# A transformer block on eight cores: the second tile of x requested by ScalarE's queue instead of the sync engine's

## The chip, the cores and the metric

One Trainium2 chip, eight cores, each with its own part of the rows of x and all of the weights; there is no exchange between cores. The metric is the device time of one execution in microseconds, which the slowest of the cores sets.

## The reference

The input x has 2 x 1024 rows of 512. What is computed, cut to its core:

```
xn = layernorm(x)                                  # over the 512 columns, no gain or bias
q, k, v = xn @ Wq + bq, xn @ Wk + bk, xn @ Wv + bv # 32 heads of 16 for q, 8 for k and v, repeated 4 times
scores = softmax(q k^T / 4)                        # 16 x 16 for each row: between the dims of a head
out = x + scores v + ffn(xn)
ffn: g = xn @ w1', u = xn @ w3', y = (silu(g) * u) @ w2'   # inner width 1792, 128 x 128 blocks scaled
```

All is fp32. The weights of the feed-forward part come with a scale for each 128 x 128 block, and biases and scales are small arrays of their own.

## The kernel before

Each core has 256 rows of x: two tiles of 128 rows, tile 0 and tile 1, kept in `acc`. The kernel is written with one program for each engine, whose order is the order of the code; engines meet only by semaphores.

To keep fp32 accuracy, operands are split into a high and a low part (`_hi`, `_lo`), and each product is three matmuls. TensorE starts with warm-up matmuls (line 208) and a matmul that spreads the scale row over the partitions (L224); then it transposes the normalised x (L218), does the gate and up matmuls of block 0 in an order of their own (L270, with a matmul that spreads the biases, L233, between them), and goes through the other 13 blocks of the inner width: gate and up (L285), down (L300), and for block 3 also queries, keys and values.

The start, with which this change deals, is serial. VectorE waits for tile 0 (`x_in[0]`), takes its statistics (L543, L545) and the negated mean (L547); waits for tile 1 (`x_in[1]`) and does the same (L549, L551); ScalarE takes the roots of both variances (L352); VectorE does a Newton step (L553 to L561) for both tiles at once and normalises tile 1 in two halves (L567), ScalarE tile 0 (L363). Then come the transposes, and on VectorE the scaling of the gate weights of block 0 (L588), their cast to the high part (L572), and the up weights (L588). GpSimd makes the high and low part of the biases when they have landed (L504, L507), and after them the low parts of the weights (L514, L519, L486).

Transfers come from two queues. The sync engine asks for both tiles of x (L184), then for weights in the order of their use, 13.6 MB in all, and at the end stores the result. ScalarE, before its own first work, asks for three small ones: `touched` (L430, 1 KB that nobody uses; only its landing is waited for, at the very end), the scale row (L432, when GpSimd has cleared its place) and the biases (L434, the same). Behind them on ScalarE stand a table load and an activation that does no more than bring in its table (L436).

Of the kernel before, what the change touches and what calls it, by code (L numbers as in the profile page):

```python
# [19 lines left out]
def fused_block(nc: bass.Bass, x, scales, biases, wq, wkv_all, w_all, out):  # L20
    T, E = x.shape
    NBLK, _, MATS, _ = w_all.shape
    KB = E // P
    TILES = T // P
# [32 lines left out]
    x_tiles = x.rearrange("(t p) e -> t p e", p=P)  # L57
# [13 lines left out]
    with ExitStack() as ctx:  # L71
        def sb(name, shape, dt=F32):
            return ctx.enter_context(nc.sbuf_tensor(name, shape, dt))
# [4 lines left out]
        def sem(name):  # L78
            return ctx.enter_context(nc.semaphore(name))

        acc = sb("acc", [P, TILES, E])
# [58 lines left out]
        x_in = [sem(f"x_in{t}") for t in range(TILES)]  # L140
# [34 lines left out]
        @block.sync  # L175
        def _(sp):
            def load_gate_up(n):
                sp.dma_start(w_raw[:, n, GATE:UP + 1], w_all[n, :, GATE:UP + 1]).then_inc(gu_in[n], 16)

            def load_down(n):  # L180
                sp.dma_start(w_raw[:, n, DOWN], w_all[n, :, DOWN]).then_inc(dn_in[n], 16)

            for t in range(TILES):
                sp.dma_start(acc[:, t], x_tiles[t]).then_inc(x_in[t], 16)  # L184
            sp.dma_start(w_raw[:, 0, GATE], w_all[0, :, GATE]).then_inc(gu_in[0], 16)
            sp.dma_start(w_raw[:, 0, UP], w_all[0, :, UP]).then_inc(up0_in, 16)
            load_gate_up(1)
            load_gate_up(2)
            load_down(0)
            load_gate_up(3)  # L190
            load_down(1)
            sp.dma_start(wkv[:], wkv_all).then_inc(wkv_in, 16)
            sp.dma_start(wq_raw[:], wq).then_inc(wq_in, 16)
            for n in range(4, NBLK):
                load_gate_up(n)
                load_down(n - 2)
            load_down(LAST - 1)
            load_down(LAST)
            for i, (t, cols, _) in enumerate(OUT_PIECES):
                sp.wait_ge(acc_done, i + 1)  # L200
                sp.dma_start(out_tiles[t][:, cols], acc[:, t, cols]).then_inc(stored, 16)
            sp.wait_ge(stored, 16 * len(OUT_PIECES))
# [146 lines left out]
        def _(act):  # L349
# [77 lines left out]
                nc.scalar.copy(h_hi[:, n % H_RING], ps_u[:, n % 2, 0:T]).then_inc(hhi_done, 1)  # L427


            act.dma_start(touched[:], w_all[0, 0:16, GATE, 0:16]).then_inc(touched_in, 16)  # L430
            act.wait_ge(row_cleared, 1)
            act.dma_start(scale_row[0:1, :], scales).then_inc(scales_in, 16)  # L432
# [349 lines left out]
```

## Time and profile before

| | us |
|---|---|
| median of 3 runs | 80.42 (80.36 to 80.88) |
| the profiled execution, its own time | 80.16 |
| its span on the slowest core (core 1) | 78.1 |
| spans of the eight cores | 77.4 to 78.1 |

The span runs from the first to the last instruction of a core; the execution's time has some 2 us more around it. Times of the profile are microseconds from the span's start. Busy times are those of each engine: PE is TensorE, PEld its weight loads, DVE VectorE, ACT ScalarE, POOL GpSimd, SP the sync engine; a name with q behind it (SPq, ACTq) is the engine's sequencer, which also issues transfers. The granted clock is TensorE's, as a share of full speed.

| engine | busy share of the span |
|---|---|
| TensorE | 92% |
| VectorE | 83% |
| GpSimd | 75% |
| ScalarE | 68% |

### The profile page before, as it was taken

What the parts mean: (1) busy time and instruction counts of PE and PEld (TensorE: products, weight loads), DVE (VectorE), ACT (ScalarE), POOL (GpSimd) and SP (SyncE); (2) the same over time, 40 slices, a digit from 0 to 9 for tenths busy, and PEclk for the clock granted to TensorE, in tenths of its full rate; (3) what the DMA queues carried; (4) which work ended last, traced back from release to release, by engine and by line L of the source; (5) the groups of instructions that cost most, each with busy time, mean ns of one, the idle gap of its engine ahead of it and who ended that gap; (6) DMA issues with size and microseconds to landing.
All of it is one profiled execution on the core that took longest, in us unless ns stands there. A gap on an engine that the chain in (4) does not pass through costs nothing.

```text
span 78.1 us, 1381 instructions; the slowest of 8 cores (77.4 to 78.1 us)
## 1 busy us (share of the span) xinstructions
PE 72.1 (92%) x476; PEld 64.4 (82%) x476; DVE 64.8 (83%) x87; ACT 52.8 (68%) x114; POOL 58.7 (75%) x45
## 2 busy tenths in 40 slices
PE   3996599999999997999999999999999999999950
PEld 1351579999898996999898989999998989898840
DVE  1188999972779991899999999889999999998660
ACT  0855499988121199987959595999982989992000
POOL 6106196999999059999796969969499999999000
PEclk9999999999999999999999999999999999999999
DMA  1889999999999999999999300000000000000034
GB/s 12 240 210 298 324 312 321 294 340 335 327 354 355 320 342 330 340 337 340 345 320 258 118 0 0 0 0 0 8 0 0 0 0 0 0 0 0 8 127 142
DMA packets 5272, 13.77 MB, mean 176 GB/s; under 512 B 621, under 2 KB 914, under 8 KB 5138
## 3 DMA queue, kind: packets, MB, share of 16 engines
q1 hardware_dynamic: 5184, 13.63, 54.1%
q10 hardware_dynamic: 82, 0.06, 0.4%
q8 instruction: 4, 0.07, 0.3%
q14 instruction: 2, 0.02, 0.1%
HBM read 13.16 MB, written 0.52 MB: 175 GB/s over the span
## 4 chain that ended last, share of the span: by engine, by line
PE 68%; DVE 12%; issue 5%; ACT 4%; DMA 4%; POOL 3%; DVEq 0%
PE ps_u L285 22%; PE ps_g L285 21%; PE ps_y L300 20%; DMA acc<-x 4%; POOL gu_lo L486 3%; DVE wq_sum L617 3%; PE ps_u L270 2%; DVE w_raw L594 2%; DVE w_raw L588 2%; ACT gu_hi L389 1%; PE ps_g L270 1%; PE ps_scale L300 1%; PE ps_kv L300 1%; DVE stats L543 1%; ACT wqkv_hi L371 1%
## 5 line engine op out<-in xcount | busy, mean ns | idle before, releaser
L486 POOL TENSOR_TENSOR gu_lo<-w_raw,gu_hi 128x1024 fp32r<-128x1024 f32 x10 | 24.7, 2466 | 2.8 <-ACT gu_hi L389 2.8
L491 POOL TENSOR_TENSOR dn_lo<-w_raw,dn_hi 128x512 fp32r<-128x512 f32 x14 | 19.3, 1386 | 3.5 <-ACT dn_hi L406 3.4
L389 ACT CAST gu_hi<-w_raw 128x1024 fp32r<-128x1024 f32 x10 | 10.5, 1048 | 5.4 <-DVE w_raw L594 5.4
L594 DVE TENSOR_TENSOR w_raw<-w_raw,ps_scale 128x1024 f32<-128x1024 f32 x10 | 12.0, 1211 | 0.0
L396 ACT ACTIVATE w_raw<-w_raw,scale 128x128 f32<-128x128 f32 x36 | 11.6, 400 | 0.0
L300 PE MATMUL ps_y<-dn_hi,h_hi 128*128 128x512 f32 x26 | 10.3, 395 | 0.0
L300 PE MATMUL ps_y<-dn_hi,h_lo 128*128 128x512 f32 x26 | 10.3, 395 | 0.0
L300 PE MATMUL ps_y<-dn_lo,h_hi 128*128 128x512 f32 x26 | 10.1, 389 | 0.0
L519 POOL TENSOR_TENSOR gu_lo<-w_raw,gu_hi 128x512 fp32r<-128x512 f32 x7 | 8.9, 1297 | 0.6 <-ACT gu_hi L383 0.6
L285 PE MATMUL ps_g<-xT_hi,gu_lo 128*128 128x256 f32 x52 | 8.5, 285 | 0.4 <-POOL gu_lo L486 0.4
L406 ACT CAST dn_hi<-w_raw 128x512 fp32r<-128x512 f32 x14 | 8.6, 622 | 0.3
L285 PEld LDWEIGHTS ps_g<-xT_hi,gu_hi 128*128 128x128 f32 x52 | 7.8, 189 | 0.8
L285 PE MATMUL ps_u<-xT_hi,gu_lo 128*128 128x256 f32 x52 | 8.4, 283 | 0.0
L285 PE MATMUL ps_u<-xT_lo,gu_hi 128*128 128x256 f32 x52 | 8.4, 283 | 0.0
L285 PE MATMUL ps_u<-xT_hi,gu_hi 128*128 128x256 f32 x52 | 8.3, 283 | 0.0
L285 PE MATMUL ps_g<-xT_lo,gu_hi 128*128 128x256 f32 x52 | 8.3, 283 | 0.0
L285 PE MATMUL ps_g<-xT_hi,gu_hi 128*128 128x256 f32 x52 | 8.3, 282 | 0.0
L421 ACT ACTIVATE gate<-ps_g 128x256 f32<-128x256 f32 x14 | 5.4, 382 | 3.4 <-PE ps_g L285 3.2
L285 PEld LDWEIGHTS ps_g<-xT_hi,gu_lo 128*128 128x128 f32 x52 | 7.1, 191 | 0.6 <-POOL gu_lo L486 0.6
L285 PEld LDWEIGHTS ps_u<-xT_hi,gu_lo 128*128 128x128 f32 x52 | 7.2, 192 | 0.0
L285 PEld LDWEIGHTS ps_g<-xT_lo,gu_hi 128*128 128x128 f32 x52 | 7.2, 192 | 0.0
L285 PEld LDWEIGHTS ps_u<-xT_lo,gu_hi 128*128 128x128 f32 x52 | 7.2, 192 | 0.0
(121 smaller groups left out, 142.6 us busy)
## 6 DMA issues: line engine op xcount, KB each, us to landing
w_raw<-w_all SPq DMA_DIRECT2D x13, 512.0 KB, 15.3
w_raw<-w_all SPq DMA_DIRECT2D x16, 256.0 KB, 14.4
wq_raw<-wq SPq DMA_DIRECT2D x1, 1024.0 KB, 12.8
acc<-x SPq DMA_DIRECT2D x2, 256.0 KB, 3.0
wkv<-wkv_all SPq DMA_DIRECT2D x1, 512.0 KB, 10.2
out<-acc SPq DMA_DIRECT2D x1, 256.0 KB, 2.3
out<-acc SPq DMA_DIRECT2D x2, 128.0 KB, 2.1
bias_raw<-biases ACTq DMA_DIRECT2D x1, 54.0 KB
```

The costliest lines, as they stand in the source:

```text
L270: last = pe.matmul(ps_m[:, 0, 0:T], w[:, 0, m, kb * P:(kb + 1) * P], xt[:, kb, :], start=first and kb == 0, stop=final and kb == KB - 1)
L285: last = pe.matmul(ps_m[:, n % 2, 0:T], w[:, n % GU_RING, m, kb * P:(kb + 1) * P], xt[:, kb, :], start=(i == 0), stop=(i == len(parts) - 1))
L300: last = pe.matmul(to, h[:, t * P:(t + 1) * P], w[:, cols], start=first and i == 0, stop=final and i == 2)
L389: nc.scalar.copy(gu_hi[:, n % GU_RING], w_raw[:, n, GATE:UP + 1]).then_inc(gu_hi_done, 1)
L396: last = nc.scalar.mul(w, w, scale[:, n, s:s + 1])
L406: nc.scalar.copy(dn_hi[:, n % DN_RING], w_raw[:, n, DOWN]).then_inc(dn_hi_done, 1)
L421: nc.scalar.activation(gate[:, n % H_RING], ps_g[:, n % 2, 0:T], ACT.Silu).then_inc(silu_done, 1)
L486: nc.gpsimd.tensor_tensor(gu_lo[:, n % GU_RING], w_raw[:, n, GATE:UP + 1], gu_hi[:, n % GU_RING].bitcast(F32), ALU.subtract).then_inc(gu_l ...
L491: nc.gpsimd.tensor_tensor(dn_lo[:, n % DN_RING], w_raw[:, n, DOWN], dn_hi[:, n % DN_RING].bitcast(F32), ALU.subtract).then_inc(dn_lo_done, 1)
L519: nc.gpsimd.tensor_tensor(gu_lo[:, n, m], w_raw[:, n, m], gu_hi[:, n, m].bitcast(F32), ALU.subtract).then_inc(gu_lo_done, 1)
L594: nc.vector.tensor_tensor(w, w, scale_operand(scale_ps[:, n], 0, 2 * KB), ALU.mult).then_inc(gu_scaled, 1)
L617: nc.vector.tensor_reduce(wq_sum[:], wq_raw[:].rearrange("p kb (n r) -> p kb n r", r=REP), AX.X, ALU.add).then_inc(wq_summed, 1)
```

## The change

The sync engine's loop over the two tiles of x becomes one request, for tile 0. The request for tile 1, with the same destination and the same semaphore, is now ScalarE's first instruction, ahead of `touched`. Line numbers below that place are one lower in the changed kernel up to this line, and the same behind it.

```diff
@@ -180,8 +180,7 @@
             def load_down(n):
                 sp.dma_start(w_raw[:, n, DOWN], w_all[n, :, DOWN]).then_inc(dn_in[n], 16)
 
-            for t in range(TILES):
-                sp.dma_start(acc[:, t], x_tiles[t]).then_inc(x_in[t], 16)
+            sp.dma_start(acc[:, 0], x_tiles[0]).then_inc(x_in[0], 16)
             sp.dma_start(w_raw[:, 0, GATE], w_all[0, :, GATE]).then_inc(gu_in[0], 16)
             sp.dma_start(w_raw[:, 0, UP], w_all[0, :, UP]).then_inc(up0_in, 16)
             load_gate_up(1)
@@ -427,6 +426,7 @@
                 nc.scalar.copy(h_hi[:, n % H_RING], ps_u[:, n % 2, 0:T]).then_inc(hhi_done, 1)
 
 
+            act.dma_start(acc[:, 1], x_tiles[1]).then_inc(x_in[1], 16)
             act.dma_start(touched[:], w_all[0, 0:16, GATE, 0:16]).then_inc(touched_in, 16)
             act.wait_ge(row_cleared, 1)
             act.dma_start(scale_row[0:1, :], scales).then_inc(scales_in, 16)
```

The start of ScalarE's program in the changed kernel (`acc<-x` is tile 1, `bias_raw` the biases, `warm` the activation for its table):

```order
L347 UNCONDITIONAL_BRANCH
L429 DMA acc<-x 128x512
L430 DMA touched<-w_all 16x16
L432 DMA scale_row<-scales 1x168
L434 DMA bias_raw<-biases 36x384
L436 ACT_TABLE_LOAD
L436 ACTIVATE warm<-eps 128x1
L356 ACTIVATE xn<-acc,less_mean 128x512
```

One request stands ahead of the three that were there; all else on ScalarE follows in the order of before. The start of the sync engine's program in the changed kernel (`w_raw<-w_all 128x512` is first the gate, then the up matrix of block 0):

```order
L175 UNCONDITIONAL_BRANCH
L183 DMA acc<-x 128x512
L184 DMA w_raw<-w_all 128x512
L185 DMA w_raw<-w_all 128x512
L178 DMA w_raw<-w_all 128x1024 x2
```

The gate matrix is now the second request and not the third, and everything behind it stands one place further ahead.

## Rows read from the trace of the kernel before

**Rows 1.** The page's first line, and busy time of each engine with its share.
```profile
span 78.1 us, 1381 instructions; the slowest of 8 cores (77.4 to 78.1 us)
PE 72.1 (92%) x476; PEld 64.4 (82%) x476; DVE 64.8 (83%) x87; ACT 52.8 (68%) x114; POOL 58.7 (75%) x45
```

**Rows 2.** Spans and granted clock of cores 1 and 6.
```profile
core 1: 78.1 us, clock 0.998
...
core 6: 77.4 us, clock 1.000
```

**Rows 3.** Chain of waits of core 1: start us, length us, what.
```profile
0.81 2.80 DMA acc<-x
...
3.63 0.71 DVE stats L543
...
4.73 0.61 DVE stats L549
...
6.50 0.41 DVE rstd L561
...
6.98 1.06 issue
...
9.07 0.43 DVE gu_hi L572
...
10.80 0.74 PE ps_u L270 x4
...
28.15 2.42 POOL gu_lo L486
...
75.34 0.42 DVE acc L738
```

**Rows 4.** Instructions in order of time, core 6, TensorE, 10 to 11 us.
```profile
10.11 0.74 PE L270 MATMUL ps_u<-xT_hi,gu_hi 128*128 128x256 f32 x4
```

**Rows 5.** The transfers of x on core 1: issue, and time to landing.
```profile
L184 SPq DMA_DIRECT2D acc<-x x2: 383/403/423, 0.8 to 1.2; - x2
...
DMA to landing us min/median/max: 2.8/3.0/3.3
```

**Rows 6.** Stretches of core 1; the last columns are clock, DMA share, GB/s.
```profile
0.00:2.40 2.40, 1.14 (x3) 0.43 (x4) 0.27 (x1) 0.19 (x1) 1.50 (x10) 1.00 0.26 22
2.40:3.10 0.70, 0.70 (x3) 0.30 (x2) 0.00 (x0) 0.70 (x1) 0.00 (x0) 1.00 0.81 300
3.10:4.00 0.90, 0.90 (x4) 0.30 (x2) 0.37 (x1) 0.69 (x2) 0.00 (x0) 1.00 0.93 290
```

**Rows 7.** The transfers of x on core 0: time to landing.
```profile
DMA to landing us min/median/max: 3.0/3.3/3.6
```

**Rows 8.** Instructions in order of time, core 1, ScalarE and its queue, to 4 us.
```profile
0.80 0.42 ACTq L430 DMA_DIRECT2D touched<-w_all  x1
...
1.87 0.31 ACTq L434 DMA_DIRECT2D bias_raw<-biases  x1
...
3.51 0.29 ACT L436 ACTIVATE warm<-eps 128x1 f32<-128x1 f32 x1
```

**Rows 9.** Instructions in order of time, core 1, GpSimd and VectorE, 6 to 9 us.
```profile
6.39 0.51 POOL L504 CAST bias_parts<-bias_raw 128x384 fp32r<-128x384 f32 x1 [4.21 <-DMA bias_raw<-biases]
...
6.94 1.50 DVE L567 TENSOR_SCALAR xn<-acc,mean_var,rstd 128x256 f32<-128x256 f32 x2
6.98 0.98 POOL L507 TENSOR_TENSOR bias_parts<-bias_raw,bias_parts 4x384 fp32r<-4x384 f32 x1
```

**Rows 10.** The same on core 7, 6 to 9 us.
```profile
6.91 0.92 DVE L567 TENSOR_SCALAR xn<-acc,mean_var,rstd 128x256 f32<-128x256 f32 x2
...
7.16 0.53 POOL L504 CAST bias_parts<-bias_raw 128x384 fp32r<-128x384 f32 x1 [4.98 <-DMA bias_raw<-biases]
...
8.46 0.59 DVE L572 CAST gu_hi<-w_raw 128x512 fp32r<-128x512 f32 x1
```

**Rows 11.** Waits of core 5 for transfers of weights.
```profile
DVE w_raw L588 <- DMA w_raw<-w_all: 0.2, 1, 0.2
```

## The prediction

> **What bounds the kernel now.** I read the spans of the eight cores first, then the chain of waits of the slowest, then the transfers' landings and the rates in the first microseconds.
>
> The profiled execution took 80.16 us; its span is 78.1 us on the slowest core, with TensorE busy for 92% of it [rows 1]. The granted clock is 0.998 and 1.000 on the two cores shown, the full one (2.4 GHz) of its two levels, so nothing is to be had there [rows 2]. The chain of core 1 has two parts [rows 3]. Until 10.80 us it is a serial start: the first tile of x lands at 3.61 (issue at 0.81 and 2.80), VectorE takes statistics of tile 0 and then of tile 1, the reciprocal root follows, then the normalised x, and the first weights. From 10.80 on it is almost only matmuls to the last addition at 75.34. The one long stretch off TensorE in the middle (it ends in the split at 28.15) hangs on matmuls before it by its own wait for a product, so it moves with them. So whatever the start gains or loses passes to the end. Core 6 bears this out: its first up matmuls start at 10.11 [rows 4] against 10.80 on core 1, 0.69 us earlier, and its span is 77.4 against 78.1, 0.7 shorter.
>
> So the question is only what the change does to the start, and there to whichever event is waited for last.
>
> **Who waits for the second tile.** Its request is the second of two on the sync engine, at 1.2 us, and the two took 2.8 and 3.3 us to land [rows 5]; the chain gives 2.80 to tile 0, so tile 1 landed at about 1.25 + 3.3 = 4.55. VectorE comes to it at 4.73, when the negated mean of tile 0 is done [rows 3]: about 0.2 us later. On core 0 the longer landing is 3.6 us [rows 7], so about 4.85, and that core's statistics of tile 1 start without a gap too. The second tile is thus just in time, and asking for it earlier is worth **nothing by itself**, while tile 0, which everything waits for, gives its time straight to the chain.
>
> **The change, part by part.**
>
> 1. *Tile 1 goes out beside tile 0.* Both have 256 KB, and both are cut over the same 16 DMA engines. In the trace they land one behind the other, 4.55 - 3.61 = 0.94 us apart. The windows say why: 22 GB/s on average up to 2.4 us, then 300 and 290 GB/s [rows 6]. 0.70 us at 300 GB/s and what came before make about 263 KB by 3.1 us, just one tile; 0.9 us more at 290 make 524 KB by 4.0, just two. Each lands some 0.5 us behind its last byte. So tile 0 lands early because its bytes go first. If the two are served in turn, tile 0 has its last byte when nearly 512 KB have moved. The price lies between 0 (its bytes still go first) and +0.94 us (it lands when tile 1 did). A gain is excluded but for a few hundredths: nothing big stood ahead of it, only a 1 KB transfer whose request now moves behind. I take **+0.7 us**: near the upper end, less about half of the 0.43 us by which tile 1's request is now earlier, since the pair as a whole can end sooner by that. Tile 1, landing with it at about 4.3, stays ahead of its use at 4.73 + 0.7.
>
> The Trainium skill (DMA: Bandwidth & Descriptors, "Issuing engines are not separate DMA queues") says that transfers of all issuing engines run on the same 16 DMA engines and interleave, and that several issuers save only issue time. The row on the landings agrees so far as one tile's bytes cost the other 0.94 us. From the same page's fit for another kind of issuer (2.0 us and bytes over 436 GB/s) an estimate for a second 256 KB would be 0.6 us; the sum by it would be 0.1 us lower.
>
> 2. *The sync engine asks for weights earlier.* Each of its requests costs 0.42 us of issue [rows 5], so gate weights of block 0 are asked for at about 1.25 instead of 1.7. Of eight cores only core 5 ever waited for weights at the start, for 0.2 us [rows 11], and it is not the slowest. On the other side, these bytes now reach the DMA engines while tile 1 is still moving. Both 0; the cover is the statistics and normalisation on VectorE.
>
> 3. *ScalarE issues one transfer more.* Its three small requests (0.80 to 2.2 us), the table load and the warming activation, which ended at 3.80, all move by 0.42 us [rows 8]. The activation then ends at 4.2; the next work on ScalarE waits for the mean at 4.73, itself later now. 0, with 0.5 us of cover, 1.2 with the delay of part 1. The scale row is needed by the spreading matmul, behind ten warm-up matmuls; it has its slack too as long as it does not land over a microsecond later.
>
> 4. *The biases land later, and that matters through GpSimd.* Two GpSimd operations on the biases start when they land: on core 1 at 6.39 (0.51 us) and 6.98 (0.98 us). The second lies exactly over the pause of 1.06 us in VectorE's normalisation (6.98 to 8.04) [rows 3], whose two halves took 1.50 us together [rows 9]; on core 7, where the biases came 0.8 us later, the two took 0.92 us, 0.58 less, and the cast of the gate weights behind them 0.59 [rows 10] where core 1's took 0.43 [rows 3]. So what a core loses here goes by where the pair falls on its VectorE, and the slowest core is one that it hits in full. With the request 0.42 later and 256 KB ahead of it in its queue, the biases should land 0.4 to 1.0 us later, and the chain they collide with is 0.7 later: the relative place moves by -0.3 to +0.3. I take **0**, with the ends -0.6 (core 1 becomes like core 7) and +0.4 (the 0.98 of the second operation strikes the cast too, which on core 7 lost 0.16, and the matmul on the biases has to wait).
>
> Sum: 80.16 + 0.7 = 80.86 for the profiled execution. The median of the runs, 80.42, is 0.26 above that execution, so **81.1 us**, +0.8%.
>
> **The rivals.** About 1% (0.8 us) is what a measurement of this kernel can tell from no change.
>
> *A queue's whole share goes in one turn, the sync engine's first.* Each DMA engine has only 8 rows of 2 KB of tile 0. If it takes all of one queue's before it turns to the other, and the sync engine's requests go first, tile 0 lands as now and the time is 80.4. For it: the trace does not show two large transfers from two queues at all. Against: ScalarE's request starts at 0.80, the sync engine's at 0.81 [rows 3, 8], so ScalarE could as well be first on some engines, and tile 0 needs all 16. Turned round (ScalarE first throughout) it gives +0.94 and 81.4, inside my range. The Trainium skill (DMA: Bandwidth & Descriptors, "Queues, rings and completion order") does say that an engine drains a packet, typically 9 to 17 descriptors, of one ring before it switches to another. Chance 0.18.
>
> *Faster, by the biases.* If they land more than about 0.7 us later against the chain, GpSimd's second operation starts after the normalisation is through, and core 1 loses its 1.06 us pause but for what it meets further down (on core 7 still 0.16 at the cast). With tile 0 unmoved this is 80.42 - 0.6 = 79.8; with tile 0 at +0.7 it makes 80.5. For it: the biases are queued behind 256 KB that were not there. Against: the slowest of eight cores counts, so all would have to leave the bad stretch together, while VectorE's chain moves by the same 0.7. Chance of ending under 80.0: 0.10.
>
> *Clearly slower.* Tile 0 takes the full 0.94, and the biases or the scale row, behind tile 1 in ScalarE's queue and beside the weights, come later than 8 us: then the second GpSimd operation hits the gate weights' cast, the bias matmul waits for it, and GpSimd's first split starts late. 0.94 and 0.4 to 0.8: 81.8 to 82.2. It decides from a landing of the biases past about 8.3 us. Chance 0.14.
>
> The forecast itself, tile 0 delayed by 0.5 to 0.94 with collisions about as now, 80.8 to 81.5, has the remaining 0.58.
>
> **How the numbers follow.** Within 1% (79.6 to 81.2) lie the first rival, most of the second, and some two thirds of the forecast: 0.18 + 0.04 + 0.40 = 0.62. Slower by over 1%: the other third of the forecast and the third rival, 0.18 + 0.14 = 0.32. Faster by over 1%: 0.06. For 8 in 10, the range runs from 80.1 (below the first rival, half of the second) to 81.8 (the lower edge of the third).
>
> **What would show it.** The landing of tile 0 in the chain of waits: 3.5 us and not 2.8 after issue. The statistics of tile 1 start right behind the negated mean, as now. The first up matmuls at about 11.5 us and the span near 78.8. The biases' landing moves to 6.8 to 7.4 on core 1, with a pause of about 1 us still in VectorE on the slowest core. The forecast is wrong if tile 0 lands at 3.6 as before; if it lands late and the end doesn't move by the same amount, the collision with GpSimd took the place of my zero, and if the chain shows VectorE waiting for tile 1, the two transfers were not shared evenly.

## The result: 3% slower, and the profile after

The changed kernel took 83.07 us (median of 4 runs, 82.85 to 83.39) against 80.65 (80.36 to 80.96) for the kernel before beside it. The ratio is 1.0319, with a 95% interval of 1.023 to 1.0409. The forecast was 81.1 us with a range up to 81.8: right in its direction, and more than three times too small in size (+0.7 us against +2.4). In some executions of any version the cores of one die (0 to 3 or 4 to 7) show a lower clock and take longer: ratios with an interval leave these out, those without one are quotients of the medians of all runs (with the one undisturbed run that each of them has, changed_again would be 1.033, hold_blocks 1.035, half_tile 1.010 and after_warm 1.023).

The eight cores of the changed kernel, with span and granted clock:

```profile
core 0: 80.2 us, clock 0.974
core 1: 78.3 us, clock 0.998
core 2: 77.6 us, clock 1.000
core 3: 79.8 us, clock 0.979
core 4: 78.1 us, clock 1.000
core 5: 81.0 us, clock 0.958
core 6: 79.9 us, clock 0.977
core 7: 77.5 us, clock 1.000
```

Before, all eight lay between 77.4 and 78.1 [rows 1]. Now they fall into two groups: cores 1, 2, 4 and 7 are where they were, and cores 0, 3, 5 and 6 take 1.7 to 3.2 us more and have lost clock. Each of the pairs 0-1, 2-3, 4-5 and 6-7 has one core in either group. The page of the slowest, core 5:

```profile
span 81.0 us, 1381 instructions; the slowest of 8 cores (77.5 to 81.0 us)
...
PE 74.3 (92%) x476; PEld 66.4 (82%) x476; DVE 63.5 (78%) x87; ACT 53.1 (66%) x114; POOL 58.7 (73%) x45
...
PEclk9999855599999999999999999999999999999999
...
acc<-x ACTq DMA_DIRECT2D x1, 256.0 KB, 5.7
acc<-x SPq DMA_DIRECT2D x1, 256.0 KB, 5.4
```

TensorE is busy for 74.3 us and not 72.1 [rows 1], with the same 476 instructions: the same work at a lower clock. The PEclk line has it between the fifth and the eighth of 40 slices (2 us each), so from about 8 to 16 us. And both tiles land 5.4 and 5.7 us after their issue, where 2.8 and 3.3 stood before [rows 5]. The chain of waits of core 5 (start, length, what), which answers to [rows 3]:

```profile
0.81 5.45 DMA acc<-x
6.28 0.70 DVE stats L543
7.37 0.61 DVE stats L549
...
9.34 0.42 DVE xn L567
9.90 1.09 PE ps_y L217 x4
10.99 0.85 PE ps_u L217 x4
...
13.64 0.85 PE ps_u L269 x4
...
78.42 0.42 DVE acc L738
```

Set against core 1, the slowest before: tile 0 is in at 6.26 and not 3.61, 2.65 us later; the up matmuls of block 0 start at 13.64 and not 10.80, 2.84 later; the last addition at 78.42 and not 75.34, 3.08 later. Nearly the whole loss is made before the first up matmul. VectorE does not wait for tile 1 here: its statistics (7.37) follow those of tile 0. Of the eight cores only core 6 waits for tile 1, for 0.2 us.

**How tile 0 comes in.** The times at which each of the 16 DMA engines reports its share of tile 0, from the semaphore's events in the trace (first, and last five):

```
before, core 5: 3.08 ... 3.38 3.41 3.44 3.49 3.49
after,  core 1: 3.49 ... 3.83 3.86 3.86 3.89 3.89
after,  core 7: 3.53 ... 3.82 3.84 4.12 4.12 4.14
after,  core 3: 4.00 ... 4.57 4.60 5.91 5.92 5.95
after,  core 5: 3.92 ... 4.55 4.67 5.08 5.11 6.25
```

On core 1 tile 0 is complete 0.3 us later than its 3.61 of before. On the bad cores shares straggle: on 3 and 5 thirteen of the sixteen are in by 4.7, the last at 5.95 and 6.25; on core 6 twelve by 4.22, the last at 5.16; on core 0 nine by 4.20 and the other seven between 4.84 and 5.72. Tile 1's last share comes 0.2 to 0.3 us behind tile 0's on six cores (core 1: 4.12, core 5: 6.51), 0.7 behind on core 2 and 1.3 on core 6. What the engines do in these stretches on core 5 and then on core 1 of the changed kernel (the last three columns are granted clock, DMA share and GB/s):

```profile
1.80:2.40 0.60, 0.60 (x3) 0.16 (x2) 0.00 (x0) 0.00 (x0) 0.38 (x2) 1.00 0.02 3
2.40:4.60 2.20, 2.20 (x6) 0.76 (x5) 0.00 (x0) 1.58 (x2) 0.00 (x0) 1.00 0.99 283
4.80:5.40 0.60, 0.60 (x3) 0.00 (x0) 0.00 (x0) 0.00 (x0) 0.00 (x0) 1.00 0.33 58
5.40:6.20 0.80, 0.30 (x1) 0.00 (x0) 0.00 (x0) 0.00 (x0) 0.00 (x0) 1.00 0.91 296
...
10.20:13.60 3.40, 3.40 (x14) 2.83 (x13) 3.37 (x7) 2.41 (x5) 2.81 (x3) 0.50 0.95 281
```

```profile
1.80:2.40 0.60, 0.60 (x3) 0.16 (x2) 0.00 (x0) 0.00 (x0) 0.38 (x2) 1.00 0.98 177
9.90:13.60 3.70, 2.42 (x17) 2.21 (x18) 3.24 (x6) 3.08 (x6) 3.62 (x4) 1.00 0.97 303
```

Core 5 is behind from its first bytes: 3 GB/s up to 2.40 us, where core 1 has 177. It is so in every pair: in this stretch the four late cores move 3 to 58 GB/s, the four others 106 to 177.

By 4.60 some 620 KB have moved on core 5, more than both tiles (524 KB), so weights were served ahead of what is left of tile 0 (the first share of the gate matrix is reported at 4.97). Then the rate falls to 58 GB/s for more than half a microsecond. Packets that are on their way then take long: of those of 2 KB that began between 4.2 and 5.1 us, some took 0.5 to 1.2 us, most of the others 0.08, and the one of 1.2 us (4.71 to 5.93) was of tile 1. That dip is not new. Core 1 of the kernel before has it too:

```profile
4.80:5.20 0.40, 0.40 (x3) 0.13 (x1) 0.40 (x1) 0.40 (x1) 0.00 (x0) 1.00 0.88 142
5.20:5.60 0.40, 0.40 (x3) 0.31 (x2) 0.33 (x3) 0.30 (x2) 0.00 (x0) 1.00 0.15 31
```

There both tiles had landed (3.61 and 4.49) before the dip, and it met only the biases and weights that nobody waited for yet. With tile 0's last shares pushed to its edge, the serial start stands behind it. On core 0 of the changed kernel the dip is shallow (139 GB/s at the least, in 5.20 to 5.60), and tile 0 was still not in before 5.72: there the account is weakest.

**What the late tile brings with it.** Waits of core 5 up to 20 us:

```profile
POOL bias_parts L504 <- DMA bias_raw<-biases: 7.5, 1, 7.5
DVE stats L543 <- DMA acc<-x: 5.1, 1, 5.1
...
PE ps_y L217 <- DVE xn L567: 2.0, 1, 2.0
...
PEld ps_scale L223 <- DMA scale_row<-scales: 1.7, 1, 1.7
```

TensorE has warmed up by 7.91, waits 2.0 us for the normalised x, and comes back at half the clock: the 10.20:13.60 stretch has 0.50, with TensorE busy throughout, where core 1 at full clock was busy for 2.42 of 3.7 us. The four transposes take 1.09 us where core 1 takes 0.63. GpSimd starts on the biases at 9.64 (6.39 on core 1 before, [rows 9]). GpSimd and VectorE on core 5:

```profile
9.34 0.95 DVE L567 TENSOR_SCALAR xn<-acc,mean_var,rstd 128x256 f32<-128x256 f32 x2
...
9.64 0.51 POOL L504 CAST bias_parts<-bias_raw 128x384 fp32r<-128x384 f32 x1 [7.46 <-DMA bias_raw<-biases]
...
10.24 0.99 POOL L507 TENSOR_TENSOR bias_parts<-bias_raw,bias_parts 4x384 fp32r<-4x384 f32 x1
```

The normalisation costs 0.95 here, not the 1.50 of [rows 9], and not the 0.73 that it has undisturbed on core 1 now. So on core 5 the collision is not the loss, and the matmul on the biases (13.11 there) waits for nothing. On core 1 of the changed kernel the late biases show in another place, on TensorE:

```profile
7.55 0.63 PE L217 MATMUL ps_y<-ident,xn 128*128 128x128 f32 x4 [0.36 <-DVE xn L567]
...
10.73 0.44 PE L232 MATMUL ps_kv<-bias_parts,ones_r 128*128 128x384 f32 x1 [0.88 <-POOL bias_parts L507]
11.01 0.63 PE L269 MATMUL ps_u<-xT_hi,gu_hi 128*128 128x256 f32 x4
```

The normalisation is free of GpSimd there, so the transposes start at 7.55 though tile 0 came 0.3 us later; but the matmul on the biases then waits 0.88 us for them, and the up matmuls start at 11.01, 0.2 later than before [rows 3].

### The profile page after: what moved, and what is told of

Read it like the earlier page. It is cut to its first block, busy times and chain, and to the rows that moved or that the text cites. A ratio compares the mean times of both kernels' runs of the same rounds, so it can differ in the third digit from the quotient of the medians.

```text
span 81.0 us, 1381 instructions; the slowest of 8 cores (77.5 to 81.0 us)
## 1 busy us (share of the span) xinstructions
PE 74.3 (92%) x476; PEld 66.4 (82%) x476; DVE 63.5 (78%) x87; ACT 53.1 (66%) x114; POOL 58.7 (73%) x45
## 4 chain that ended last, share of the span: by engine, by line
PE 85%; DMA 7%; DVE 4%; issue 1%; ACT 0%
PE ps_u L284 23%; PE ps_g L284 23%; PE ps_y L299 22%; DMA acc<-x 7%; PE ps_g L269 4%; PE ps_kv L245 3%; PE ps_g L245 3%; PE ps_u L269 2%; PE ps_y L217 1%; PE ps_u L217 1%; PE ps_scale L299 1%; PE ps_kv L299 1%; DVE stats L543 1%; DVE stats L549 1%; DVE xn L567 1%
## 5 line engine op out<-in xcount | busy, mean ns | idle before, releaser
L606 DVE TENSOR_TENSOR ps_u<-gate,ps_u 128x256 f32<-128x256 f32 x14 | 5.9, 421 | 3.1 <-PE ps_u L269 1.6
L284 PEld LDWEIGHTS ps_u<-xT_hi,gu_hi 128*128 128x128 f32 x52 | 7.2, 192 | 0.0
```

Of the source, the lines that this page charges most:

```text
L284: last = pe.matmul(ps_m[:, n % 2, 0:T], w[:, n % GU_RING, m, kb * P:(kb + 1) * P], xt[:, kb, :], start=(i == 0), stop=(i == len(parts) - 1))
L606: nc.vector.tensor_tensor(up, gate[:, n % H_RING], up, ALU.mult).then_inc(prod_done, 1)
```

## The experiments

The theory after the result (A): with the weights queued right behind it, tile 0 runs into the dip on half of the cores; the idle TensorE then loses its clock. Rivals: (B) it is ScalarE's first transfer, when it is large, that does the harm; (C) only the bytes ahead of tile 0 count, so the two tiles' sharing is the whole loss; (D) the lost clock is most of it; (E) the late biases are. The experiments ran on other chips of the same kind, where TensorE's granted clock was 0.81 on most cores from some 17 to 21 us on (0.85 as a mean), so that the kernel before takes 86.4 us and more there. Only ratios to the kernel before on the same chip are compared. A ratio without an interval is good to perhaps a percent, and a difference between ratios of two chips has the errors of both.

### The changed kernel again

No edit; label changed_again.

> The changed kernel itself, unedited, on a chip whose granted clock was 0.85 of full speed from about 20 us on in the last runs, for the others to be compared with. Theory A (tile 0 shares, and on some cores its last share falls into the pause of the DMA engines that comes while the sync engine's weights are queued): ratio to the kernel before 1.03, tile 0 landing at 3.9 to 4.3 us on about half of the cores and at 5.2 to 6.4 on the others. Theory D (the loss comes mostly from the granted clock after TensorE stood idle): the same landings, but a smaller ratio than 1.02 where the clock is low anyway.

90.17 against 86.95 us, some 1.037: the loss is no smaller on a chip whose clock is low later on, against what D expected. Tile 0's statistics start at 6.33, 6.25, 6.08 and 6.57 on cores 0, 2, 5 and 7 and at the usual 4 us on the others: again one core of each pair, but not the same ones. In the profiles of after_warm and hold_blocks below it is cores 1, 3, 4, 7 and 1, 3, 5, 7.

### ScalarE's request second in its queue

```diff
-            act.dma_start(acc[:, 1], x_tiles[1]).then_inc(x_in[1], 16)
             act.dma_start(touched[:], w_all[0, 0:16, GATE, 0:16]).then_inc(touched_in, 16)
+            act.dma_start(acc[:, 1], x_tiles[1]).then_inc(x_in[1], 16)
```

> The changed kernel with ScalarE's two first requests exchanged: the 1 KB transfer `touched` first (0.8 us), tile 1 second (about 1.25 us, when the sync engine asked for it before). Theory A (sharing and pause): tile 0 lost its place because two queues share the DMA engines from the start, and its last share then ran into a pause of the DMA engines at 4.3 to 5.5 us that is there in the kernel before as well. Here tile 0 has a head start of 0.43 us, so it is delayed by about half: landing of tile 0 at 3.9 to 4.3 on most cores, some core still caught in the pause; 81 to 82.5 us. Theory B (the first transfer of ScalarE's queue is what is slow if it is large): all of the loss goes, 80.4 us. Theory C (only the bytes ahead count, there is no pause): 80.8 us.

x1_after_touched: ratio 1.0537 (1.0429 to 1.0646). The expectation missed: tile 0 was not delayed at all (3.4 to 4.0 on all cores); tile 1, issued 0.43 us later, landed at 6.4 to 8.8. VectorE on core 2, with the wait before each in brackets:

```profile
3.74 0.69 DVE L543 BATCH_NORM_STATS2 stats<-acc 128x6 f32<-128x512 f32 x1 [2.54 <-DMA acc<-x]
...
8.78 0.69 DVE L549 BATCH_NORM_STATS2 stats<-acc 128x6 f32<-128x512 f32 x1 [3.94 <-DMA acc<-x]
```

So 0.43 us decide who gets the engines. B falls, and so does C with its 80.8: with a 1 KB transfer first on ScalarE the loss is larger, not gone. Asked for at the same time as the first weights (1.24 and 1.23 us), a tile loses to what the sync engine has queued.

### ScalarE's request last

```diff
             act.dma_start(bias_raw[0:BIAS_LO + REP, :], biases).then_inc(bias_in, 16)
+            act.dma_start(acc[:, 1], x_tiles[1]).then_inc(x_in[1], 16)
```

(and taken out of its first place)

> The changed kernel with tile 1 as ScalarE's last request, behind the biases (about 2.2 us), so 1.4 us behind tile 0. Tile 0 lands as before the change (3.6). Tile 1 now shares with the weights that the sync engine asked for from 1.25 us on, lands at 5 us or later and is waited for by VectorE, which comes to it at 4.7; on some cores it meets the pause. Theory A: 81.5 to 83 us, with the wait on tile 1 and not on tile 0. Theory B: no large first transfer, so 80.5 us.

act_last: 1.0695 (1.0626 to 1.0764), far more than the 1 to 3% expected. Issued at 2.2, tile 1 landed between 8.8 and 11.0 us: 256 KB took up to 8.8 us beside the weights of the sync engine.

### Half of tile 1 from each queue

```diff
             sp.dma_start(acc[:, 0], x_tiles[0]).then_inc(x_in[0], 16)
+            sp.dma_start(acc[64:128, 1], x_tiles[1][64:128]).then_inc(x_in[1], 16)
...
-            act.dma_start(acc[:, 1], x_tiles[1]).then_inc(x_in[1], 16)
+            act.dma_start(acc[0:64, 1], x_tiles[1][0:64]).then_inc(x_in[1], 16)
```

(VectorE then waits for 32 on `x_in[1]`)

> A dose of the change: ScalarE asks first for 64 of the 128 rows of tile 1 (128 KB), the sync engine for tile 0 and then for the other 64 rows. Theory A (sharing, then the pause for what is late): tile 0 has at most 128 KB of others among its bytes, so it lands up to 0.45 us later, at 3.9 to 4.2, ahead of the pause on nearly every core; 80.8 to 81.5 us. Theory B (the first large transfer of ScalarE's queue disturbs): as slow as the change, 83 us.

half_tile: 88.15 us (86.88 to 89.61) against 86.77, about 1.016, without an interval, since the runs scatter. Tile 0's statistics started at 3.67 to 4.49, and VectorE waited for tile 1 on two cores, 0.6 and 1.0 us. With less in the way of tile 0 the harm seems to be less; it is no gain either.

### The gate matrix from ScalarE's queue instead

```diff
-            sp.dma_start(w_raw[:, 0, GATE], w_all[0, :, GATE]).then_inc(gu_in[0], 16)
...
+            act.dma_start(w_raw[:, 0, GATE], w_all[0, :, GATE]).then_inc(gu_in[0], 16)
             act.dma_start(touched[:], w_all[0, 0:16, GATE, 0:16]).then_inc(touched_in, 16)
```

(in the kernel before)

> The kernel before, both tiles of x on the sync engine, but the gate matrix of block 0 (256 KB) requested by ScalarE as its first transfer instead of by the sync engine. Theory A: tile 0 shares the DMA engines with it as with tile 1, and tile 1 comes later still and falls into the pause: tile 0 at 4.0 to 6 us, tile 1 later, 83 us or more. Theory B: as slow too, 83 us. A rival in which the two tiles of x disturb each other (neighbouring rows of one tensor): about 80.4 us.

gate_on_act: 1.053 (1.0474 to 1.0586). Tile 0 came in at 4.05 to 6.2, on one core of each pair late, tile 1 at 5.9 to 7.7. So it need not be a tile of x: 256 KB of weights on the second queue at the start do it too.

### One queue, tile 1 first

```diff
-            for t in range(TILES):
+            for t in (1, 0):
```

(in the kernel before)

> The kernel before with the sync engine's two requests for x exchanged: tile 1 first, tile 0 second, both in one queue. Tile 0 then lands after just 256 KB more, without any second large queue. Theory A: landing of tile 0 at 4.5 us on every core, just ahead of the pause, about 0.9 later than before; 81.2 to 81.6 us, and none of the cores at 5.4 us after issue. Theory B: the same. Theory C (bytes ahead only): the same 0.94, 81.4 us; if this is as slow as the changed kernel (83 us), then two queues have nothing to do with it.

one_queue_swapped: 1.0232 (1.0195 to 1.0269). Tile 0 lands where tile 1 did, its statistics start at 4.35 to 4.75 on seven cores, some 0.8 us later than before, and 0.8 us is 0.9%. The other 1.4% are more than the delay, and neither A nor C had them. On one core (6) a single share of tile 0 was late, 5.82 behind fifteen by 4.51. And on cores 0, 1, 4, 6 and 7 the clock fell. Core 0:

```profile
7.00:9.00 2.00, 0.10 (x1) 0.13 (x2) 1.90 (x5) 0.91 (x2) 1.49 (x2) 1.00 1.01 352
9.00:12.00 3.00, 3.00 (x13) 2.42 (x13) 2.91 (x7) 1.81 (x4) 1.32 (x2) 0.51 0.98 287
```

TensorE had been idle for nearly all of 7 to 9 us, then the granted clock is 0.51. Idle time alone does not tell: cores 3 and 5 of the same execution were idle for 2.56 and 2.46 us before the transposes and kept 1.00.

### The same two kernels with longer warm-up

```diff
-WARM_UP, WARM_UP_MORE = 10, 4
+WARM_UP, WARM_UP_MORE = 10, 10
```

The kernel before, with this edit:

> The control for the runs with more warm-up: the kernel before with ten instead of four warm-up matmuls behind the matmul on the scales. In the kernel before the granted clock does not fall at the start, so the theory that warm-up only heals the fall of the clock gives the same time as before, or up to 0.3% more where the transposes are held up by it (they start at 7.2 to 8.3 us, the warm-up may run to 8.3). If warm-up itself is worth something here, the gain of the changed kernel with more warm-up was not about the change.

before_warm: 0.998 (0.9946 to 1.0014): the longer warm-up alone does nothing. The swapped order with it:

> Tile 0 as the second transfer of the sync engine's queue, with ten warm-up matmuls. Without them it had cost 2.3%, with tile 0 only 0.7 to 0.9 us later than before and TensorE at half clock for a stretch on half of the cores. Theory A (landing passes to the end one to one, the clock adds on top): 0.8 to 1.0 us, ratio 1.009 to 1.014. If the warm-up changes nothing: 1.023, and the clock was not what doubled the loss.

swapped_warm: 1.0099 (1.0048 to 1.0151), against 1.0232. In the profiled execution tile 0's statistics start at 4.28 to 4.82 and no stretch up to 16 us has a lower clock; it is the fastest of the ten (86.99 us, median 87.98), and in some of the others a few cores show a lower mean clock (0.83). So 0.7 to 0.9 us more on tile 0's landing cost 1.0%, 0.4 to 1.3 us, of one size with the delay; the longer warm-up took back the other 1.3%, and what it changes in the profiles is the clock. The changed kernel with it:

> The changed kernel with ten instead of four warm-up matmuls behind the matmul on the scales, 2.6 us more of work on TensorE while it waits for the transposes. It leaves the transfers alone. If the half clock that the slow cores of the changed kernel show from about 10 to 14 us is part of the loss, it goes: the granted clock near 1.0 and the time lower by 0.5 to 1.0 us than the changed kernel, 82.2 us. If the clock is no part of it (the work behind hides it), 83.1.

after_warm: 88.72 against 86.77, about 1.022, with tile 0 late as ever (up to 6.4) and a granted clock of 1.00 in all three stretches from 5.5 to 15 us on every core. So about 1 to 1.5% of the 3.2 to 3.7% was clock, and D falls as the main cause.

### Weights held until tile 0 is in

```diff
             sp.dma_start(acc[:, 0], x_tiles[0]).then_inc(x_in[0], 16)
+            sp.wait_ge(x_in[0], 16)
             sp.dma_start(w_raw[:, 0, GATE], w_all[0, :, GATE]).then_inc(gu_in[0], 16)
```

> The changed kernel, but the sync engine waits for the landing of tile 0 before it asks for any weights. The weights come some 3 us late, so the end is late for certain (84 to 86 us); what counts is the landing of tile 0. Theory A with the pause brought about by the amount that is queued: with only 512 KB asked for, tile 0 lands at 3.9 to 4.3 us on all cores, none caught. If the pause comes at a fixed time or has another cause, some cores still see tile 0 past 5 us. Theory B: tile 0 past 5 us on about half of the cores.

hold_weights: 1.0122 (1.0084 to 1.0159), from two executions. The expectation was off both ways: the held weights did not make the end late, and tile 0 is not in by 4.3 everywhere; its statistics start at 4.1 to 5.2. One core of each pair is still 0.4 to 1.0 us behind the other, but none has stragglers: on the slowest, core 7, its shares come steadily (4.69 4.76 4.87 4.91 5.13) and the biases by 5.8. Tile 1 still shares with tile 0 here, so sharing (C) is not the whole: what the queued weights did is 2% of the 3.2% (2.5 of the 3.7), with about a percent of error, as the two ratios come from different chips. The kernel before with the same wait, as a control for what the hold itself costs:

> The kernel before, but the sync engine waits for the landing of tile 0 (3.6 us) before it asks for any weights; both tiles in its own queue. The changed kernel with that hold had cost 1.2% only. Theory A: the hold takes away the pause, so the biases land by 5 us and nothing straggles; what is left of the cost is the weights' 2 us delay: the gate matrix lands at about 6.5 to 7.5, VectorE comes to it at 7.5 to 8.4. 0 to +0.6%, so 0.6 to 1.2% of the 1.2% were the sharing. If the hold itself costs 1.2% or more here, then sharing cost nothing once the weights were held, and the whole loss of the change is the weights' competition with the two tiles.

before_hold: 0.9975 (0.9934 to 1.0016): nothing. And the hold placed behind the gate and up matrices of block 0, so that only the rest waits:

> The changed kernel, but behind tile 0, gate and up of block 0 (256 KB each) the sync engine waits for tile 0 before it asks for the 512 KB transfers of the next blocks. At most 1 MB is asked for at the start. Theory A with the pause brought about by the amount that is queued: fewer cores catch it; tile 0 at 3.9 to 5.1 us on all cores as with all weights held, ratio 1.01 to 1.02. If the pause needs only the first two matrices, tile 0 straggles past 5.2 us as in the changed kernel, ratio 1.03.

hold_blocks: 89.86 against 86.95, about 1.033: as without a hold, tile 0 at 5.7 to 6.5 on one core of each pair. The first 512 KB of weights are enough to do it. The last step, weights held and longer warm-up together:

> The changed kernel with the weights held until tile 0 has landed, and ten warm-up matmuls: both suspects (the weights' run-ahead, the clock) taken out, sharing of the two tiles alone left. Tile 0 lands at 4.1 to 5.1 us. Theory A: ratio 1.005 to 1.012, what sharing costs by itself. If it is 1.02 or more, something else of the change is still in it.

changed_hold_warm: 1.0042 (0.9992 to 1.0092), tile 0's statistics at 3.9 to 4.8. Core 5, tile 0 and TensorE behind it:

```profile
4.78 0.69 DVE L544 BATCH_NORM_STATS2 stats<-acc 128x6 f32<-128x512 f32 x1 [3.58 <-DMA acc<-x]
```

```profile
9.00:12.00 3.00, 2.61 (x19) 2.00 (x18) 2.40 (x5) 2.78 (x4) 2.19 (x2) 1.00 0.81 265
```

Two tiles that go out together are worth 0.35 us by themselves, if anything. The interval holds 1; against the two controls (0.9975 and 0.998, if they add) it could be up to 0.9%.

### The collision with the biases, by itself

```diff
             pool.wait_ge(bias_in, 16)
+            pool.wait_ge(xn_dve_done, 2)
...
             pool.wait_ge(bias_hi_done, 1)
+            pool.wait_ge(gate0_hi_done, 1)
```

(in the kernel before: GpSimd's two operations on the biases wait for the normalisation and for the cast of the gate weights)

> The kernel before, with the first GpSimd operation on the biases held until VectorE has normalised x, and the second until the cast of the gate weights is done. It tests the fourth part of the prediction: that GpSimd's operations on the biases, where they overlap VectorE's small operations and its normalisation, cost the slowest core up to 1 us. If so the pause in VectorE before the normalisation goes on every core, the first up matmuls start 5.6 us behind the landing of tile 0 and not 6.5, and the time falls by 0.5 to 0.9 us, to 79.7. If the lock between the two engines costs nothing at the end, or the biases become the bound for the matmuls, 80.4 or more.

bias_placed: 0.9963 (0.9935 to 0.999). GpSimd and TensorE on core 1:

```profile
7.58 0.51 POOL L505 CAST bias_parts<-bias_raw 128x384 fp32r<-128x384 f32 x1 [5.41 <-DVE xn L569]
8.63 1.01 POOL L509 TENSOR_TENSOR bias_parts<-bias_raw,bias_parts 4x384 fp32r<-4x384 f32 x1 [0.54 <-DVE gu_hi L574]
```

```profile
9.97 0.63 PE L270 MATMUL ps_u<-xT_hi,gu_hi 128*128 128x256 f32 x4
```

The collision is gone: up matmuls at 9.97, 6.36 us after tile 0's statistics start at 3.61, where they took 7.17 (3.63 to 10.80). Yet of these 0.8 us on core 1 only 0.3 reach the end, less than the 0.5 to 0.9 expected. E is too small to explain the loss: the whole collision, removed from the kernel before, is worth 0.4%, and on core 5 of the changed kernel no matmul waits for the biases. With the hold added:

> A version meant to be better than both kernels: the kernel before, the weights held until tile 0 has landed (no cost by itself: 0.9975), and GpSimd's two operations on the biases placed behind the normalisation and behind the cast of the gate weights (0.9963 by itself). If the two gains add: 0.993 to 0.995. If the hold had gained only since it moved the biases' landing away from VectorE's normalisation, the second edit takes the same gain: 0.996.

hold_bias: 0.9973 (0.9929 to 1.0017). The two don't add up. bias_placed is the fastest version of the study; its interval ends at 0.999, so it beats the kernel before by a hair.

## Why the prediction was wrong, point by point

- **"Asking for tile 1 earlier is worth nothing by itself; tile 0 gives its time straight to the chain."** Right in the main. In the changed kernel VectorE waits for tile 1 on one core of eight, for 0.2 us, and one_queue_swapped with the long warm-up gives 0.9 us of end (0.4 to 1.3) for 0.7 to 0.9 us of landing. Where the clock falls, the end loses more than the landing does.
- **Step 1, tile 0 at +0.7 us, ends 0 and +0.94.** Mis-sized on both groups of cores. On the four good ones tile 0's statistics start at 3.92 to 4.24, where these cores had 3.63 to 4.07: +0.2 to +0.3 each. On core 1 the pair is complete at 4.12 where it was 4.49, sooner by one issue less a bit, and tile 0 lands 0.23 ahead of that; on the other three it is complete only 0.05 to 0.2 us sooner. There spans are within 0.2 us of before. On the other four it landed 1.5 to 2.8 us later, past the upper end, which was taken from where tile 1 had landed. That bound held only for two tiles sharing with each other, and forgot who else was in the queue. The Trainium skill (DMA: Bandwidth & Descriptors, "Issuing engines are not separate DMA queues") says that what several engines issue interleaves on the same DMA engines, and that only issue time is saved; the trace agrees with both: on six of eight cores the last shares of the two tiles come 0.2 to 0.3 us apart, and the pair is done at most 0.37 us sooner, where one issue takes 0.42 [rows 5].
- **Step 2, weights asked for earlier: 0.** This is the step that failed. It noted that the weights now reach the DMA engines while x is still moving, and priced it from who waits for weights, not from what they take from x. Holding them until tile 0 is in takes the ratio from 1.0319 to 1.0122, with before_hold (0.9975) as the control that the hold gives nothing by itself. That is some 1.6 us, the largest term, where the prediction had 0.
- **The clock.** The first part said that nothing was to be had there, and the sum has no term for a loss. It has one: idle for about 2 us before the transposes, TensorE comes back at 0.50 on core 5 and stays so until 16 us; the other three late cores have 3.4 us of it each. By the warm-up pairs it is 1.3% in one_queue_swapped, 0.8% with the weights held, and 1 to 1.5% in the changed kernel. In the kernel before, TensorE already stood idle ahead of the transposes, for 1.16 us on core 1, 1.47 on core 6 and 2.29 on core 4, with the clock at 1.00; a later tile adds to that wait, and the prediction did not look at it. How long an idle stretch costs the clock does not come out of these runs: 2.29 us kept it there, 1.99 lost it on core 5 of the changed kernel.
- **Steps 3 and 4, the small transfers later by 0.4 to 1.0 us.** Mis-sized: GpSimd starts on the biases at 7.8 to 9.8 us (before 4.7 to 7.3; on core 1 they land 2.7 us later, at 8.97), the scale row at up to 6.5, and TensorE waits 0.8 us for it on core 5 (its weight load 1.7). The zero for the end came out near the truth on core 1, but as a difference: VectorE's pause is gone, as the end -0.6 had it, and the bias matmul waits 0.88 us, as the end +0.4 had it. And what the collision costs in the kernel before is 0.4% (bias_placed).
- **The rivals.** "A queue's whole share in one turn" fell: the last shares of both tiles come 0.2 to 0.3 us apart on six cores, and tile 0 lands later than before on all eight. "Faster by the biases" fell: they came far later than its 0.7 us, and on core 1 the pause did go, but its gain ended in TensorE's wait for the same biases. "Clearly slower" had the right side and the wrong mechanism: it asked for the biases past 8.3 us, which came true on five of eight cores, one of them core 1 (9.10), whose span is 78.3 with it and was 78.1 without.

The runs make a ladder: 1.0319 as changed, 1.0122 with the weights held, 1.0042 with the warm-up as well. So the weights in the way are 2.0%, the clock that is lost even without them 0.8%, sharing alone 0.4%, each with an error of 0.5 to 1 points, and from three chips. Taken in the other order, the warm-up first, the clock gives 1 to 1.5% and the weights 1.8%: part of what the weights cost is clock, since it is the late tile that leaves TensorE idle.

**What stays open.** Why it is one core of each pair. The pattern stands in five profiles at its full size (after, changed_again, after_warm, hold_blocks, gate_on_act) and in hold_weights at less, with the late member changing, and no run here keeps one member of a pair quiet. What the traces do show: in all six the late member is the one whose first 2 KB packet of x or weights starts later, at 2.01 to 2.55 us where its partner's starts at 1.78 to 2.00; and its recording begins only some 12 us before its first instruction, its partner's earlier, in most pairs by 0.1 ms or more. In the kernel before, the same kind of core is some 0.2 us behind in its first packet (2.02 to 2.10) and 0.1 to 0.4 us in tile 0. So which core will be late can be told before tile 0 has moved; why is not shown. What the dip at 4 to 6 us is; it stands in the kernel before too and was only seen, not moved. The queued weights do not make it: with them held, packets of the biases that started at 4.1 to 4.6 us on core 7 still took 0.4 to 0.9 us. And that the dip makes the stragglers is argued from their times on both sides of it, not shown by a run without it.

## What to carry to other kernels

A transfer that the start waits for competes with everything that is queued by the time its last byte moves, so price such a change by what else is in the queues then (here weights that VectorE first touched at 7.64 us on core 1), not by the two transfers that change places. A second queue gave back one issue (0.4 us) at best here, and cost several times that. If the first input must come later for whatever reason, look whether TensorE's warm-up still reaches the first real matmul; if not, the delay may cost more than its length.

## What the runs showed of the hardware

- A 256 KB transfer asked for 0.43 us behind the sync engine's one and beside its weights landed at 6.4 to 8.8 us (x1_after_touched); asked for at 2.2 us, at 8.8 to 11.0 (act_last). With the queue order of before, the same tile, issued at 1.24, took 3.3 on core 1.
- The DMA engines have a dip in their rate between 4 and 6 us, deep on some cores and shallow on others: 31 GB/s in 5.20 to 5.60 us (before, core 1), 58 GB/s in 4.80 to 5.40 (after, core 5), 139 GB/s in 5.20 to 5.60 (after, core 0). Packets under way in it took up to 1.2 us on core 5, where most of 2 KB take 0.08.
- On core 5 of the changed kernel the granted clock went from 1.00 to 0.50 after 1.99 us without matmuls, and the four transposes take 1.09 us for 0.63. On core 4 of the kernel before it stayed at 1.00 over 2.29 us without, and on cores 3 and 5 of one_queue_swapped over 2.56 and 2.46.
- A late share is that of single DMA engines: on core 5 the last one came 1.14 us behind the fifteenth, and on core 6 of one_queue_swapped one came 1.31 us behind the rest.
- In each pair of cores 0-1, 2-3, 4-5 and 6-7 one starts to move data later: in the changed kernel 3 to 58 GB/s against 106 to 177 in 1.80 to 2.40 us, and it is the one whose tile 0 is late.
